# 39 expert blocks, a written-out state-space loop, gate products from activations in place, and one call for the router product

## What was changed

The expert loops run over 39 blocks, and what doesn't divide by the unrolling is written out behind the loop. TensorE's loop over batches 1 to 3 is written out; the other engines keep theirs. The gate products read the activations where they lie, the copy MXB and its transfers go, and XN3 has memory of its own, so that the normalization waits for the transposes of the batch before and not for the gate products. The router product inside the state-space part is made in one call, at step 1.

```diff
+TILES = NT + NE - 1
 def steps(eng, n, lag, unroll):
-    assert lag <= unroll and n % unroll == 0
+    assert lag <= unroll
...
-    for t in range(n, n + lag):
+    for t in range(n // unroll * unroll, n + lag):
         yield t, t % unroll
...
-        MXB = sb("MXB", [P, KT, S], stack=mam)
+        XN3 = sb("XN3", [P, TB, D], stack=mam)
-        XN3 = MXB[:, :, :].rearrange("p k (t c) -> p (k t) c", c=D)
...
-                for t, u in steps(pe, MT, 2, 8):
+                for t, u in steps(pe, TILES, 2, 8):
...
-                        mm = pe.matmul(ps[:, 2 + c % 2, :], MXB[:, kt, c * P:(c + 1) * P], wz[:, kt, :],
+                        mm = pe.matmul(ps[:, 2 + c % 2, :], XNT[:, kt, b * XCOLS + PAD + c * P:b * XCOLS + PAD + (c + 1) * P], wz[:, kt, :],
...
-                        if normed is not None and s == 0:
+                        if normed is not None and s == 1:
                             pe.wait_ge(tr_out, 2 * NT + normed * TB + (TB + 2))
-                            half_transposed(wrouter, normed, 0)
-                        if normed is not None and s == 1:
-                            half_transposed(wrouter, normed, 1)
+                            rows_transposed(2, wrouter, normed)
...
-                with pe.Fori(1, NB) as b:
+                for b in range(1, NB):
                     for ct in range(CT_TILES):
                         convolution_tile(b, ct)
-                    pe.wait_ge(mxb_ready, b * 16 + 16)
                     pe.wait_ge(st_done, b * TB + 1)
...
-                def last_normalize(b, i, z_used):
+                def last_normalize(b, i):
                     if i == 0:
                         dve.wait_ge(ln_rs, 2 * NB + b + 1)
-                        dve.wait_ge(z_ready, z_used)
+                        dve.wait_ge(tr_ready, 2 * NT + b * TB + 2)
```

More of the change, by code:

```diff
@@ L105, in transposed_before @@
 def transposed_before(use, b):
-    return use * NB + (b if use < 2 else 2 * b)
+    return use * NB + b
 def steps(eng, n, lag, unroll):
-    assert lag <= unroll and n % unroll == 0
+    assert lag <= unroll
     for t in range(unroll):
@@ L119, in steps, with slot_uses @@
             yield i * unroll + u, u
-    for t in range(n, n + lag):
+    for t in range(n // unroll * unroll, n + lag):
         yield t, t % unroll
+def slot_uses(slot, slots):
+    return len(range(slot, TILES, slots))
 def live(t, n):
@@ L416, in build @@
         cum_ready, staged = sem("cum_ready"), sem("staged")
-        mxb_ready, conv_ready, conv_out = sem("mxb_ready"), sem("conv_ready"), sem("conv_out")
+        conv_ready, conv_out = sem("conv_ready"), sem("conv_out")
         tap_first, tap_done, xc_ready, cz_ready = sem("tap_first"), sem("tap_done"), sem("xc_ready"), sem("cz_ready")
@@ L526, in load_rows @@
                     for s in range(Y_SLOTS):
-                        sp.wait_ge(y_stored[s], 16 * (MT // Y_SLOTS) * (n + 1))
+                        sp.wait_ge(y_stored[s], 16 * slot_uses(s, Y_SLOTS) * (n + 1))
                 u = g % ROW_TURNS
@@ L533, in mamba @@
             def mamba():
-                sp.wait_ge(y_out, MT + 2)
+                sp.wait_ge(y_out, TILES + 2)
                 for dst, src in ((wci, w_conv_in), (wz, w_z)):
@@ L540, in mamba @@
                 sp.dma_start(wout[:], w_out).then_inc(w_out_proj, 16)
-                def load_activations(b):
-                    sp.dma_start(MXB[:, :, :], XNT[:, :, ds(b * XCOLS + PAD, S)]).then_inc(mxb_ready, 16)
                 def move_c(b):
@@ L549, in move_c @@
                     sp.dma_start(CZ[0:SN, :], XC[SN:2 * SN, CT_TILES - 1, :]).then_inc(cz_ready, 16)
[L551 to L558, removed]
+                for b in range(NB):
+                    move_c(b)
             mixture(0)
@@ L707, in mixture @@
                 pool.wait_ge(route, n * ROUTE_STEPS + 36)
-                for t in range(MT + STORE_LAG + 2):
-                    if t < MT:
-                        pool.wait_ge(xrT_ready, n * MT + t + 1)
+                for t in range(TILES + STORE_LAG + 2):
+                    if t < TILES:
+                        pool.wait_ge(xrT_ready, n * TILES + t + 1)
                         pool.indirect_dma_start(XR[:, t % 4, :], None, xs_dram,
@@ L713, in mixture @@
                     y = t - STORE_LAG
-                    if 0 <= y < MT:
-                        pool.wait_ge(y_out, n * MT + y + 3)
+                    if 0 <= y < TILES:
+                        pool.wait_ge(y_out, n * TILES + y + 3)
                         pool.indirect_dma_start(ys_dram, bass.IndirectOffsetOnAxis(IDY[:, y:y + 1], 0),
@@ L718, in mixture @@
                     if y >= 2:
-                        pool.wait_ge(y_stored[(y - 2) % Y_SLOTS], 16 * ((n * MT + y - 2) // Y_SLOTS + 1))
+                        slot = (y - 2) % Y_SLOTS
+                        pool.wait_ge(y_stored[slot], 16 * (n * slot_uses(slot, Y_SLOTS) + (y - 2) // Y_SLOTS + 1))
                         pool.sem_inc(ys_free, 1)
@@ L886, in rows_transposed_out @@
                 act.activation(LGT[:, :], ps[0:2 * FEW, 6, :], ACT.Copy).then_inc(rowsT_out, 1)
[L888 to L891, removed]
             def silu(n, t, m):
@@ L932, in mixture @@
                             act.activation(xs, xs, ACT.Copy, scale=SRS[:, row:row + 1]).then_inc(xs_done_act, 1)
-                for t, u in steps(act, MT, 2, 4):
-                    i = n * MT + t
-                    if live(t, MT):
+                for t, u in steps(act, TILES, 2, 4):
+                    i = n * TILES + t
+                    if live(t, TILES):
                         act.wait_ge(xrT_ready, i + 5)
@@ L940, in mixture @@
                                        ACT.Copy).then_inc(xrT_out, 1)
-                    if live(t - 1, MT):
+                    if live(t - 1, TILES):
                         v = (u - 1) % 2
@@ L945, in mixture @@
                         act.activation(SGR[:, v, :], ps[:, 2 + v, 0:F], ACT.Silu).then_inc(sgr_done, 1)
-                    if live(t - 2, MT):
+                    if live(t - 2, TILES):
                         v = (u - 2) % 4
@@ L1006, in mix_batch @@
                             act.activation(BCT[:, s % 2, :], ps[:, 1, 0:P], ACT.Copy).then_inc(bct_out, 1)
-                        if normed is not None and s < 2:
-                            half_transposed_out(normed, s)
+                        if normed is not None and s == 1:
+                            rows_transposed_out(2, normed)
                         if 1 <= s <= TB:
@@ L1267, in rows_transposed @@
                 mm.then_inc(rowsT_ready, 1)
[L1269 to L1275, removed]
             def rows_back(rows, place):
@@ L1370, in mixture @@
                 pe.wait_ge(route, n * ROUTE_STEPS + ROUTE_STEPS)
-                for t, u in steps(pe, MT, 2, 8):
-                    i = n * MT + t
-                    if live(t, MT):
-                        pe.wait_ge(xr_in[u % 4], (n * (MT // 4) + t // 4 + 1) * 16)
+                for t, u in steps(pe, TILES, 2, 8):
+                    i = n * TILES + t
+                    if live(t, TILES):
+                        pe.wait_ge(xr_in[u % 4], (n * slot_uses(u % 4, 4) + t // 4 + 1) * 16)
                         pe.wait_ge(xrT_out, i + 1)
@@ L1503, in mix_batch @@
                         if normed is not None and s == 2:
-                            pe.wait_ge(rowsT_out, transposed_before(2, normed) + 2)
+                            pe.wait_ge(rowsT_out, transposed_before(2, normed) + 1)
                         if normed is not None and s == 3:
@@ L1534, in mamba @@
                             convolution_tile(0, ct)
-                    if b == 1:
-                        pe.wait_ge(mxb_ready, 16)
                     for c in GATES_AFTER[b]:
@@ L1905, in mixture @@
                 dve.wait_ge(route, n * ROUTE_STEPS + ROUTE_STEPS)
-                for t, u in steps(dve, MT, 1, 4):
-                    i = n * MT + t
-                    if live(t, MT):
+                for t, u in steps(dve, TILES, 1, 4):
+                    i = n * TILES + t
+                    if live(t, TILES):
                         e = dve.value_load(EID[0:1, ds(t, 1)], min_val=0, max_val=NE - 1)
@@ L2151, in mamba @@
                     for c in range(TB):
-                        last_normalize(b - 1, c, b * TB + (TB + 1))
+                        last_normalize(b - 1, c)
                         if c + 2 < TB:
@@ L2161, in mamba @@
                 for c in range(TB):
-                    last_normalize(NB - 1, c, NT + 1)
+                    last_normalize(NB - 1, c)
                 gated_up(1, 0, 1)
```

## The computation

```python
x = x + attention(layernorm(x))      # 16 heads of 16
x = x + ffn(layernorm(x))            # router, 8 experts, one shared expert
x = x + state_space(layernorm(x))    # convolution, gate z, chunked scan, out projection
x = x + ffn(layernorm(x))            # the same weights again

def ffn(x):                          # x: 4096 x 256
    logits = x @ router_w
    e = argmax(logits); xs = x * sigmoid(max(logits))
    out = silu(xs @ gate_w[e]) * (xs @ up_w[e]) @ down_w[e]      # row by row
    return out + silu(x @ shared_gate_w) * (x @ shared_up_w) @ shared_down_w
```

## The kernel as it stood

| | before |
|---|---|
| time, median of 3 runs | 1813.46 us (1812.56 to 1817.37) |
| the profiled execution: its time, its span | 1816.96 us, 1815.2 us |
| TensorE busy | 1715.2 us (94%) |
| VectorE busy | 1287.9 us (71%) |
| ScalarE busy | 940.6 us (52%) |
| GpSimd busy | 504.9 us (28%) |
| granted TensorE clock, mean | 0.982 |

### One profiled run, no edit

The page is one execution under the profiler, slowest core; times in us unless marked ns, Lnnn a source line. Parts: engine busy times, 40 slices in busy tenths (PEclk is TensorE's granted clock), DMA queues, the critical chain, the costliest instruction groups (busy, mean ns, idle before and its releaser), DMA issues.

```text
span 1815.2 us, 27571 instructions
## 1 busy us (share of the span) xinstructions
PE 1715.2 (94%) x8974; PEld 873.8 (48%) x8975; DVE 1287.9 (71%) x2537; ACT 940.6 (52%) x1848; POOL 504.9 (28%) x597
## 2 busy tenths in 40 slices
PE   5999999999999999999998999988999999989998
PEld 3233342333323333232274699544646474656995
DVE  5899878888888887889366433576686766764334
ACT  1277666677666775767732333245363736323331
POOL 4120111100121110110312566211616160734661
PEclk8699999999999999999999999998999999999999
DMA  3322211122222012220212323410000000043226
GB/s 86 59 36 36 36 36 44 18 34 36 52 43 36 17 21 36 36 36 1 94 64 108 107 93 92 138 41 23 1 30 1 29 0 23 0 167 101 92 90 200
DMA packets 70553, 99.62 MB, mean 55 GB/s; under 512 B 12977, under 2 KB 54066, under 8 KB 70194
## 3 DMA queue, kind: packets, MB, share of 16 engines
q1 hardware_dynamic: 61042, 76.05, 17.2%
q0 software_dynamic: 7680, 20.98, 3.7%
q10 hardware_dynamic: 1728, 1.27, 0.2%
HBM read 44.39 MB, written 23.07 MB: 37 GB/s over the span
## 4 chain that ended last, share of the span: by engine, by line
PE 73%; DVE 9%; POOL 7%; issue 6%; ACT 3%; DMA 1%; DVEq 0%; POOLq 0%; SPq 0%; ACTq 0%
PE ps L1125 13%; PE ps L1151 13%; PE ps L1139 11%; PE ps L1386 4%; PE ps L1105 3%; PE ps L1478 3%; PE ps L1468 3%; PE ps L1338 3%; DVE MX L1648 3%; PE ps L1292 2%; PE ps L1297 2%; PE ps L1396 2%; POOL experts_y L716 2%; POOL XR L711 2%; PE ps L1114 2%
## 5 line engine op out<-in xcount | busy, mean ns | idle before, releaser
L859 ACT ACTIVATE PB<-ps 128x512 f32<-128x512 f32 x1024 | 547.1, 599 | 248.5 <-PE ps L1139 246.6
L1648 DVE TENSOR_REDUCE MX<-ps 128x1 f32<-128x512 f32 x1024 | 639.0, 680 | 35.2 <-PE ps L1125 29.8
L1125 PE MATMUL ps<-KS,QS 96*128 96x512 bf16 x1024 | 400.4, 392 | 10.3 <-DVE MX L1648 9.7
L1139 PE MATMUL ps<-QS,KS 99*128 99x512 bf16 x1024 | 347.4, 381 | 2.5 <-ACT PB L859 2.3
L1151 PE MATMUL ps<-PB,VQ 128*32 128x512 f32 x2048 | 275.7, 605 | 0.1
L1125 PEld LDWEIGHTS ps<-KS,QS 96*128 96x128 bf16 x1024 | 99.4, 97 | 337.8 <-DVE MX L1648 279.9
L1386 PE MATMUL ps<-XRT,WT 128*128 128x128 f32 x1280 | 156.1, 275 | 3.0 <-DVE WT L1911 3.0
L1139 PEld LDWEIGHTS ps<-QS,KS 99*128 99x128 bf16 x1024 | 99.7, 98 | 118.2 <-ACT PB L859 52.4
L1386 PEld LDWEIGHTS ps<-XRT,WT 128*128 128x128 f32 x1280 | 149.4, 192 | 3.5 <-issue 1.9
L629 POOL TENSOR_TENSOR HML<-R,zeros 128x512 bf16<-128x512 f32 x30 | 38.3, 1275 | 321.3 <-DVE R L1628 321.3
L637 POOL TENSOR_TENSOR VQ<-VS,zeros 128x512 f32<-128x512 f32 x16 | 20.3, 1269 | 319.4 <-PE ps L1151 240.1
(11 more groups left out here) (249 smaller groups left out, 2453.4 us busy)
## 6 DMA issues: line engine op xcount, KB each, us to landing
QS<-HML SPq DMA_DIRECT2D x192, 64.0 KB, 3.4
KS<-HML SPq DMA_DIRECT2D x96, 128.0 KB, 4.4
ARENA<-in_w_gu SPq DMA_DIRECT2D x16, 512.0 KB, 6.9
experts_x<-XS SPq DMA_DIRECT2D x16, 512.0 KB, 2.9
XS<-experts_y SPq DMA_DIRECT2D x16, 512.0 KB, 5.1
XIN<-in_x SPq DMA_DIRECT2D x16, 256.0 KB, 4.4
X<-in_x SPq DMA_DIRECT2D x4, 1024.0 KB, 9.9
WD<-in_w_down SPq DMA_DIRECT2D x2, 2048.0 KB, 9.3
```

The costliest lines, as they stand in the source:

```text
L859: act.activation(PB[:, ks % 2, m, :], ps[:, (step * QH + m) % SCORE_BANKS, :], ACT.Exp, scale=float(HD) ** -0.5).then_inc(exp_done, 1)
L1125: pe.matmul(ps[:, ROW_BANK + unit % ROW_BANKS, :], QS[0:ROWS, q % STACKS, half, m, qt * P:(qt + 1) * P], KS[0:ROWS, q % STACKS, m, kh * HA ...
L1139: pe.matmul(ps[:, n % SCORE_BANKS, :], KS[0:SROWS, slot, m, kt * P:(kt + 1) * P], QS[0:SROWS, slot, half, m, :], start=True, stop=True).th ...
L1648: dve.tensor_reduce(MX[:, n:n + 1], ps[:, ROW_BANK + unit % ROW_BANKS, :], AX.X, ALU.max).then_inc(max_taken, 1)
```

## Forecast, written ahead of the run

The prediction took TensorE to bound the kernel in all three places. It summed 5.7 us for the blocks and 3.9 us for the router product to 9.6 us, from 1813.5 to 1803.9 us, predicting 1804 us, range 1799 to 1808.

## Timing with the edit

The edit hardly moved the run time (-0.31%).

| | before | after |
|---|---|---|
| time, median of 20 runs each, taken side by side | 1816.10 us | 1810.41 us |
| ratio, 95% interval | | 0.9969 [0.9962, 0.9976] |
| the profiled execution's span | 1815.2 us | 1808.6 us |
| TensorE busy | 1715.2 us | 1709.2 us |
| VectorE busy | 1287.9 us | 1284.4 us |

The kernel is 5.7 us faster, or 0.31% (4.4 to 6.9 us by the interval), where 9.6 us were forecast from a lower start, the median of three runs.

What follows compares the result with a forecast made beforehand.

Steps and rivals of the forecast that it cites:

- the block taken out of each expert loop: Both expert loops: TensorE bounds them at 2.87 us a block, so one block less in each removes 5.7 us.
- the router product in one call: State-space loop, three batches: TensorE reaches the mixing 1.8 us earlier, VectorE follows by 1.3 us; 3.9 us in all.
- the cases that the forecast named: Whole 1.8 us carries: 1802 us; mixing keeps its old rhythm: 1807.7; written-out loop makes TensorE wait for instructions: 1819.
- the mixing keeps its old rhythm: State-space batches: case beside the forecast 1803.9 us, in which the time would be 1807.7 us.
- Putting the loop's writing-out at nothing: TensorE's loop over batches: its turn shows no gap on TensorE, so writing it out removes none.
- the gate products from the activations in place, and the transfers that went: State-space part: put at nothing, as the copy of the activations is not waited for on the chain.
- The loop's feared cost: Written-out batch loop: TensorE waits for its instructions, 5 us for each of three batches, making the time 1819 us.

## Looking back

### Why the prediction was right and where it was wrong

What made the kernel faster is the block taken out of each expert loop. Forecast were 5.7 us for the two, at TensorE's 2.87 us a block, also in the first loop, where GpSimd's gathers wait for TensorE's transposes. With 39 blocks and nothing else of the change the kernel took 1811.56 us against 1817.06, 5.5 us less. In the trace of the whole change the second loop is 2.87 us shorter, and in the first the last gather on the chain starts 91.50 us after the loop's first product, against 94.38 before; VectorE's additions behind it start at 122.51 us, against 125.73. This step held.

The step that failed is the router product in one call: 1.3 us were forecast for each of three batches of the state-space part, because TensorE would reach the mixing 1.8 us earlier and VectorE would follow by all but 0.5 us. That VectorE would not follow all the way was right; but its work was priced too low, and the 1.3 us rest on no reading of how long it takes to build its matrices. At the start of a batch's mixing VectorE builds the matrices of the first two chunks of 128 tokens, 0 and 1, ahead of the sums of chunk 0, and GpSimd's first decay products run at the same time. The trace of the kernel before has VectorE at this work from 1353.74 to 1359.48 us without a wait for another engine, and then 0.41 us of waiting for TensorE: with its work starting where it did, not more than 0.41 us was to be had. After the change TensorE waits 1.00 us for chunk 0's matrix, whose four scaling steps take 2.94 us; without GpSimd beside them they take 1.14. Four kernels about this, all with 39 blocks and the written-out loop, make a square of batch times:

| time of a batch | router product in two half calls | in one call | worth of the one call |
|---|---|---|---|
| GpSimd's products whole | 94.20 us | 94.05 us | 0.15 us |
| GpSimd's products cut at the start of the mixing | 94.19 us | 92.86 us | 1.33 us |

The call brought 0.15 us a batch, 0.45 us in three instead of 3.9. With 40 blocks and the rest of the change a batch took 94.16 us, so the 0.15 is itself uncertain by about 0.1 us; beside the 1.2 us that GpSimd takes from it this is little. That the call is worth 1.33 us once GpSimd is out of the way, close to the 1.3 forecast, is luck: VectorE then waits 0.52 us for TensorE and is no limit at all. The 1.33 us is what TensorE gains, less than 1.8 because it now waits 0.46 us for ScalarE's copy of chunk 0's rows, which ran under the first half call before. Of the cases that the forecast named, the one in which the mixing keeps its old rhythm came nearest.

Putting the loop's writing-out at nothing missed a little. With the loop written out and the half calls kept, a batch took 94.20 us instead of 94.40; the pause of 0.18 us that TensorE made ahead of the first half call in the loop is gone. The trace of the kernel before shows it as idle time put down to no other engine. The 39 blocks alone left a batch at 94.39 us. The gate operand and the rows' own memory came with the written-out loop in that kernel, so that the pause goes by the loop is likely, not shown alone. The convolution and gate products ahead of it take the same time (32.78 us against 32.77 from the batch's start), so the gate products from the activations in place, and the transfers that went, moved nothing there, as forecast. The loop's feared cost, TensorE waiting for its instructions, doesn't show in any batch.

The sum is now 5.7 + 3 x 0.35 = 6.8 us, inside the 4.4 to 6.9 us of the measurement. The forecast time was low by 6.5 us: 2.8 us are the sum's (9.6 against 6.8), 2.6 us the start's (1813.5 from three runs, where 20 runs have a median of 1816.1), and the last 1.1 us lie within the interval.

The profiled pair differs by 6.6 us, and not all of it is the change: 1.2 us lie ahead of the first expert loop, whose first product starts at 1031.61 us before and 1030.43 after. The windows view of the kernel after, around chunk 1 of batch 3 (stretch, length, busy time by engine, and behind the last comma the granted clock, DMA share, GB/s):

```profile
1540.00:1547.00 7.00, 5.22 (x38) 3.92 (x37) 6.19 (x15) 1.64 (x4) 2.37 (x3) 1.00 0.00 0
1547.00:1551.00 4.00, 4.00 (x20) 2.19 (x19) 2.50 (x7) 0.32 (x2) 3.31 (x5) 0.58 0.00 0
```

In most of these last 4 us TensorE ran at the lower level of 1.2 GHz, after 7 us at 2.4 GHz in which it was busy 5.22 us; batch 3 took 94.66 us, 0.6 more than the two others. Such stretches fell in different places in these executions, in the kernel before too (0.72 from 1628.40 to 1633.60), and the batches compared above are those without one.

### What to carry to other kernels

As long as the next engine's own work stays where it is, a call taken from TensorE is worth at most the time for which that engine waits for it now: read the idle time ahead of its next instruction and not the length of the call. Here the wait was 0.41 us and a batch gained 0.35 in all; with GpSimd's products cut, the wait was 1.37 us and the call was worth 1.33. Price the other engine's work by the very instructions that would run there, with what the other engines do beside them: the same four steps took 1.14 us or 2.94. Look for what the call was covering, as here ScalarE's copy. And start from many runs when a few microseconds are at stake: three runs were 2.6 us off.

### What the runs showed of the hardware

VectorE and GpSimd held each other up. VectorE's scaling steps, whose matrix inputs both lie in SBUF, took 2.94 us for four beside GpSimd's products and 1.14 without. Who was held up went by who began: where VectorE's product MTM started together with GpSimd's XDEC, MTM took 0.69 us and XDEC 1.59; where XDEC began 0.35 us ahead, XDEC took 1.04 us and MTM 1.23. Cut to 4 columns, XDEC still took 0.74 us when it began 0.01 us behind MTM. VectorE's product GM, which reads one input from PSUM, took 0.28 or 0.29 us in all these timelines, also in the middle of an XDEC (1356.79 in the kernel before). The Trainium skill, page "SBUF — State Buffer", section "Who interferes with whom", says that a VectorE instruction with two SBUF inputs contends with a GpSimd instruction that reads SBUF; the trace agrees. The trace counts the time held up as busy time, not as a wait: the same four steps are longer, with no idle time between them.

The router product of 1024 tokens took 1.91 us in one call of 8 recorded products, as long as the 4 products of a half call (1.90): the two halves, on different columns of the array, overlap. The Trainium skill, page "TensorEngine Tiling (Array Packing)", section "Key Properties", states that tiles of the array operate independently; the trace agrees.
